# First attention of an eight-core transformer kernel: the values of the unit two back stand directly behind the scores, are read out of PSUM one step sooner, and GpSimd waits for VectorE in the normalising

## The chip, the cores and the metric

The kernel runs on the 8 cores of one Trainium2 chip, each with its own share of the batch (2 of 16 sequences) and no traffic between cores. The metric is the device time in microseconds of the slowest core, a median over runs. A core has TensorE (PE: matmuls; its weight loads are shown as PEld), VectorE (DVE), ScalarE (ACT), GpSimd (POOL) and SyncE (SP, which here only issues transfers). Each engine runs its own instructions in the order in which they were written and waits only on semaphores. A matmul's result lands in one of eight PSUM banks, from which VectorE or ScalarE must read it out.

## The reference

Three attention layers and an MLP, all in float32. The change lies in the first attention alone:

```python
def _L0_xattn_ref(z1ss, u1ss, Wqkv0, Wqkv1, Winj0, Winj1, Wo, bo, r_w_bias):
    D_MODEL, N_HEAD, D_HEAD = 128, 16, 64
    ...                                   # w_heads: projections of z1ss and u1ss, added
    q, k, v = jnp.split(w_heads, 3, axis=1)
    ...
    rq = q + r_w_bias[None, :, :, None]
    score = jnp.einsum('bndi,bndj->bnij', rq, k) * SCALE
    prob = jax.nn.softmax(score, axis=-1)
    attn_vec = jnp.einsum('bnij,bndj->bndi', prob, v)
    attn_vec = attn_vec.reshape(bsz, N_HEAD * D_HEAD, qlen)
    attn_out = jnp.einsum('od,bdl->bol', Wo, attn_vec) + bo[None, :, None]
    x = attn_out + z1ss
    m = jnp.mean(x, axis=1, keepdims=True)
    var = jnp.var(x, axis=1, keepdims=True)
    return (x - m) * jax.lax.rsqrt(var + LN_EPS)

x = _L0_xattn_ref(x, ctx_2048, ...)       # (16, 128, 256)
x = _L1_xattn_ref(x, ctx_2048, ctx_2048, ...)   # two cross attentions and an MLP on x
```

## The kernel before, in words

The first attention runs over 16 units, one per step s of a loop that every engine has in its own program. A unit is one batch entry b (of 2) and one pair of heads p (of 8): s = 2p + b. The two heads of a pair are called A and B (x = 0, 1 in the code). Even steps have b = 0, odd ones b = 1. Matmuls that need float32 precision are done in three passes on a high and a low part of each operand ("split").

The work of a unit u is spread over three steps:

- Step u: TensorE makes the scores of both heads (`scores0`, L968, banks SB). VectorE takes the negated maximum of each row (L801, nmaxA and nmaxB). ScalarE takes the exps with their sums (L569, pA and pB; each is an ACTIVATE and a read of the accumulator). VectorE takes the reciprocals of the sums (L810) and scales pA in two instructions (L814); GpSimd scales pB in one (L441), as soon as the second reciprocal is there.
- Step u+1: TensorE transposes pA and pB (`transposes0`, L983, banks TB).
- Step u+2: VectorE copies the transposed half A to SBUF (`pt_a`, L725, pTA), ScalarE the half B (`pt_b`, L517, pTB); TensorE multiplies them with the values (`weighted0`, L998, bank AVB).

When both units of a pair are in AVB, ScalarE reads the bank out as a high part (`av_high`, L522, av_hi), VectorE as a low part (`av_low`, L720, av_lo), and TensorE multiplies them with the output weights (`out_product0`, L146 to L148 with av_lo and av_hi), adding up in one bank over the pairs.

In between TensorE makes the projections for later pairs, one or two per step (`project`, L146 to L148; their order stands in the table SELF_STEPS, 3 projections of the second attention among them), whose results ScalarE and VectorE evacuate (`evac`: q0h, k0h, v0_sb or k_sb; q0l, k0l or v_sb), and all of ScalarE, VectorE and GpSimd split the weights that arrive (`split`: L477, L690, L417). In step 11 VectorE also makes c_lo (L821).

The order within a step is written out by hand. TensorE before: scores of s, first projection, transposes of s-1, values of s-2, second projection if there is one, output product of pair p-2 in even steps from p = 2 on. Two waits matter: the scores of s wait for both exps of s-1, since the banks SB are the same ones (`pe.wait_ge(exp0_done, 2 * s)`), and the values of an even unit wait until AVB has been read out by both engines.

VectorE before: copy pTA of s-2, in even steps the read-out av_lo of pair p-2, the two maxima, evacuation, split, reciprocals, scaling of pA. ScalarE before: copy pTB of s-2, in even steps the read-out av_hi of pair p-2, evacuation, split, exps.

After the loop a "bridge" does the last transposes, values and output products, with projections of the second attention between them.

Of the kernel before, what the change touches and what calls it, by code (L numbers as in the profile page):

```python
# [32 lines left out]
PAIRS = 8  # L33
# [123 lines left out]
def build(nc, d, out):  # L157
    with ExitStack() as ctx:
# [243 lines left out]
        def _(pool):  # L402
# [31 lines left out]
            for s in range(UNITS):  # L434
                p, b = divmod(s, 2)
                for piece in SPLIT_SELF.get(s, []):
                    split(piece)

                pool.wait_ge(rec0_done, 2 * s + 2)
                factor = rsum[1][:, b, :].rearrange("p (i o) -> p i o", o=1).to_broadcast([P, 2, L])  # L440
                pool.tensor_tensor(probs[1][b][:], probs[1][b][:], factor, ALU.mult).then_inc(normB_done, 1)  # L441
                if s == SHIFT_STEP - 2:
                    pool.wait_ge(shift_rows_in, 32)
                    pool.tensor_tensor(shift_diff, shift_rows, shift_off, ALU.subtract).then_inc(shift_ready, 1)
                if s == 4:
                    bias_k(0)
# [14 lines left out]
        def _(act):  # L461
# [57 lines left out]
            def av_high(p):  # L519
                act.wait_ge(av0_done, 2 * p + 2)  # L520
                wait(act, w0_done, p)
                act.activation(av_hi[:], AVB[:], ACT.Copy).then_inc(av0_hi_ready, 1)  # L522
# [29 lines left out]
            for s in range(UNITS):  # L552
                p, b = divmod(s, 2)
                if p >= 1:
                    pt_b(s - 2)
                if b == 0 and p >= 2:
                    av_high(p - 2)
                for job in SELF_STEPS[s - 1] if s else []:
                    if job[0] in ("q0", "k0"):
                        evac(job)  # L560
                for piece in SPLIT_SELF.get(s, []):
                    split(piece)
                for x in range(2):
                    act.wait_ge(max0_done, 2 * s + x + 1)
                    if p >= 1:

                        act.wait_ge(t0_done, 2 * (s - 2) + x + 1)
                    for it in range(2):
                        ins = act.activation(probs[x][b][:, it, :], SB[x][:, L * it:L * it + L], ACT.Exp,  # L569
                                             bias=nmax[x][:, b, it:it + 1], accum_out=sums[x][:, b, it:it + 1])  # L570
                    ins.then_inc(exp0_done, 1)
# [12 lines left out]
            split_next = iter(SPLIT_BRIDGE)  # L584
            evac_next = iter(job for job in BRIDGE if job[0] == "K")
            pt_b(UNITS - 2)
            av_high(PAIRS - 2)
            pt_b(UNITS - 1)
            split(next(split_next))
            av_high(PAIRS - 1)  # L590
# [86 lines left out]
        def _(dve):  # L677
# [115 lines left out]
            for s in range(UNITS):  # L793
                p, b = divmod(s, 2)
                if p >= 1:
                    pt_a(s - 2)
                if b == 0 and p >= 2:
                    av_low(p - 2)
                for x in range(2):
                    dve.wait_ge(s0_done, 2 * s + x + 1)  # L800
                    dve.tensor_reduce(nmax[x][:, b, :], SB[x][:].rearrange("p (i j) -> p i j", i=2), AX_X, ALU.max,  # L801
# [3 lines left out]
                        evac(job)  # L805
                for piece in SPLIT_SELF.get(s, []):
                    split(piece)
                for x in range(2):
                    dve.wait_ge(exp0_done, 2 * s + x + 1)
                    dve.reciprocal(rsum[x][:, b, :], sums[x][:, b, :]).then_inc(rec0_done, 1)  # L810
# [13 lines left out]
            split_next = iter(SPLIT_BRIDGE)  # L824
            evac_next = iter(job for job in BRIDGE if job[0] == "V")
            pt_a(UNITS - 2)
            av_low(PAIRS - 2)
            pt_a(UNITS - 1)
            evac(next(evac_next))
            split(next(split_next))  # L830
# [80 lines left out]
        def _(pe):  # L911
# [157 lines left out]
            for s in range(UNITS):  # L1069
                p, b = divmod(s, 2)  # L1070
                scores0(s)
                for job in SELF_STEPS[s][:1]:
                    project(job)
                if s:
                    transposes0(s - 1)
                if p >= 1:
                    weighted0(s - 2)
                for job in SELF_STEPS[s][1:]:
                    project(job)
                if b == 0 and p >= 2:  # L1080
                    out_product0(p - 2)
                if s == UNITS - 4:
                    pe.wait_ge(c_lo_ready, 1)
# [174 lines left out]
```

## Time and profile before

| | |
|---|---|
| median of 3 runs | 263.75 us (263.26 to 264.31) |
| the profiled execution | 265.28 us, span of its slowest core 263.5 us |
| spans of its cores | 260.9 to 263.5 us |
| mean granted TensorE clock, cores 0 to 3 / 4 to 7 | 0.971 / 0.990 (medians) |
| busy: TensorE, VectorE, ScalarE, GpSimd | 250.5, 197.4, 189.5, 97.2 us |
| loop of the first attention | 19.1 us (first scores) to 104.95 us (last transposes) |

The profiled execution is one run of the program; its own time is compared with its own trace, and the median with other medians. A busy share is an average over all stages. Within a stage the question is which engine's instructions stand without a gap, and, where there is a gap, what ended it. All rows are of the slowest core, core 2.

### The profile page before, as it was taken

The numbers are of one execution on the slowest core, as the hardware profiler recorded it, in microseconds if no ns is written. First come the engines' busy times: TensorE is split into PE (matmuls) and PEld (weight loads), VectorE is DVE, ScalarE is ACT, GpSimd is POOL, SyncE is SP. The second block draws the span as 40 slices with busy tenths as digits, with TensorE's granted clock in tenths as the row PEclk, the third lists the DMA queues.
The fourth block names the chain that finished last, engine by engine and source line by source line (L and its number), as shares of the span: only waits on it lengthen the run. The fifth ranks groups of instructions, "written<-read, shape, count | busy, mean of one in ns | idle before, by whom it ended". The sixth has DMA issues, their size and how long they took to land.

```text
span 263.5 us, 5724 instructions; the slowest of 8 cores (260.9 to 263.5 us)
## 1 busy us (share of the span) xinstructions
PE 250.5 (95%) x1966; PEld 224.9 (85%) x1966; DVE 197.4 (75%) x449; ACT 189.5 (72%) x493; POOL 97.2 (37%) x82
## 2 busy tenths in 40 slices
PE   6599999999999998999999999999989999999896
PEld 5588977787778676779899999999979999998795
DVE  1459998879788998549667878986846789986632
ACT  4469885878667885656887788955678889965480
POOL 1375454335132553422652223442625254510100
PEclk9688999999999999999999999999899989999999
DMA  6988244742120234162584632544734255800001
GB/s 154 261 211 234 85 133 124 96 94 87 75 74 9 80 104 137 27 215 80 152 243 96 167 144 85 162 162 94 143 123 162 81 180 165 96 2 0 2 1 40
DMA packets 10076, 30.18 MB, mean 115 GB/s; under 512 B 1120, under 2 KB 2880, under 8 KB 10048
## 3 DMA queue, kind: packets, MB, share of 16 engines
q1 hardware_dynamic: 9616, 28.25, 38.6%
q10 hardware_dynamic: 432, 1.57, 2.8%
q8 instruction: 16, 0.26, 0.4%
q14 instruction: 12, 0.10, 0.1%
HBM read 29.54 MB, written 0.28 MB: 113 GB/s over the span
## 4 chain that ended last, share of the span: by engine, by line
PE 67%; DVE 14%; ACT 9%; issue 6%; DMA 3%; SPq 0%; ACTq 0%; DVEq 0%
PE bank L146 16%; PE bank L148 13%; PE bank L147 13%; PE bank L998 5%; PE bank L968 5%; PE bank L983 4%; PE bank L1124 4%; PE bank L1043 4%; PE bank L1034 3%; DMA u_raw<-in_u 3%; DVE pA L814 2%; ACT v_sb L628 2%; ACT pB L569 1%; ACT long_hi L477 1%; DVE v_sb L715 1%
## 5 line engine op out<-in xcount | busy, mean ns | idle before, releaser
L417 POOL TENSOR_TENSOR short_lo<-raw,short_hi 128x576 fp32r<-128x576 f32 (+1 forms) x34 | 48.7, 1435 | 62.5 <-ACT short_hi L477 62.5
L417 POOL TENSOR_TENSOR long_lo<-raw,long_hi 128x576 fp32r<-128x576 f32 x17 | 25.6, 1504 | 42.7 <-ACT long_hi L477 42.6
L477 ACT ACTIVATE short_hi<-raw 128x1024 fp32r<-128x1024 f32 (+1 forms) x34 | 34.2, 1010 | 2.8 <-DMA raw<-in_w_halves 2.8
L628 ACT ACTIVATE v_sb<-bank,c_nmax 128x129 f32<-128x129 f32 x64 | 22.9, 364 | 14.8 <-DVE c_nmax L874 14.3
L690 DVE TENSOR_TENSOR short_lo<-raw,short_hi 128x448 fp32r<-128x448 f32 (+1 forms) x34 | 25.6, 753 | 3.5 <-ACT short_hi L477 3.5
L441 POOL TENSOR_TENSOR pB<-pB,rsumB 128x512 f32<-128x512 f32 x16 | 17.1, 1068 | 29.7 <-DVE rsumB L810 29.7
L569 ACT ACTIVATE pA<-bank,nmaxA 128x256 f32<-128x256 f32 x32 | 14.9, 470 | 12.8 <-DVE nmaxA L801 12.4
L146 PE MATMUL bank<-q0h,long_hi 128*128 128x256 f32 x64 | 20.9, 327 | 1.8 <-DVE v_sb L715 1.4
L814 DVE TENSOR_SCALAR pA<-pA,rsumA 128x256 f32<-128x256 f32 x32 | 22.1, 732 | 0.0
L777 DVE TENSOR_SCALAR v_sb<-v_sb,c_rsum 128x128 f32<-128x128 f32 x64 | 20.5, 361 | 1.1
L504 ACT ACTIVATE k_sb<-bank,small 128x256 f32<-128x256 f32 x32 | 13.4, 474 | 9.9 <-PE bank L148 9.7
L1124 PE MATMUL bank<-k_sb,v_sb 128*128 128x129 f32 x128 | 20.1, 280 | 0.2
L1043 PE MATMUL bank<-v_sb 128*128 128x128 f32 x128 | 19.8, 277 | 0.0
L146 PE MATMUL bank<-c_lo,short_hi 128*128 128x256 f32 x64 | 19.4, 303 | 0.0
L146 PE MATMUL bank<-long_lo,av_hi 128*128 128x256 f32 x64 | 18.6, 291 | 0.2 <-DVE av_lo L765 0.2
L146 PE MATMUL bank<-short_lo,c_hi 128*128 128x256 f32 x64 | 18.7, 292 | 0.0
L871 DVE COPY v_sb<-bank 128x256 f32<-128x256 f32 x32 | 13.5, 423 | 6.5 <-PE bank L1034 6.4
L622 ACT ACTIVATE av_hi<-bank,small 128x256 fp32r<-128x256 f32 x32 | 15.2, 475 | 4.3 <-PE bank L1043 4.3
L147 PE MATMUL bank<-c_hi,short_lo 128*128 128x256 f32 x64 | 18.2, 285 | 0.0
L147 PE MATMUL bank<-q0h,long_lo 128*128 128x256 f32 x64 | 18.2, 285 | 0.0
L148 PE MATMUL bank<-q0h,long_hi 128*128 128x256 f32 x64 | 18.2, 285 | 0.0
L765 DVE SCALAR_TENSOR_TENSOR av_lo<-bank,small,av_hi 128x256 fp32r<-128x256 f32 x32 | 15.3, 478 | 3.9 <-ACT av_hi L622 3.6
(162 smaller groups left out, 888.1 us busy)
## 6 DMA issues: line engine op xcount, KB each, us to landing
raw<-in_w SPq DMA_DIRECT2D x47, 512.0 KB, 3.9
raw<-in_w_halves SPq DMA_DIRECT2D x4, 256.0 KB, 5.6
v_sb<-shift_dram ACTq DMA_DIRECT2D x2, 512.0 KB, 6.2
u_raw<-in_out_biases SPq DMA_DIRECT2D x6, 128.0 KB, 8.7
shift<-shift_dram SPq DMA_DIRECT2D x1, 512.0 KB, 7.7
shift<-shift_dram ACTq DMA_DIRECT2D x1, 512.0 KB, 6.7
X<-in_x SPq DMA_DIRECT2D x1, 256.0 KB, 2.8
u_raw<-in_u SPq DMA_DIRECT2D x1, 256.0 KB, 6.7
```

The costliest lines, as they stand in the source:

```text
L146: pe.matmul(out, w_hi, m_lo, start=start, stop=False, skip_group_check=skip)
L147: pe.matmul(out, w_lo, m_hi, start=False, stop=False, skip_group_check=skip)
L148: return pe.matmul(out, w_hi, m_hi, start=False, stop=stop, skip_group_check=skip)
L417: pool.tensor_tensor(lo[:, cut], raw_of(piece)[:, cut], hi[:, cut].bitcast(F32), ALU.subtract).then_inc(split_lo_pool, 1)
L477: act.activation(hi[:, cut], raw_of(piece)[:, cut], ACT.Copy).then_inc(split_hi_act, 1)
L569: ins = act.activation(probs[x][b][:, it, :], SB[x][:, L * it:L * it + L], ACT.Exp, bias=nmax[x][:, b, it:it + 1], accum_out=sums[x][:, b, ...
L628: ins = act.activation(cp[u % 3][:, b, :], SB[u % 2][:, 256 * b:256 * b + P + 1], ACT.Exp, bias=c_nmax[:, u % 3, b:b + 1], accum_out=c_sum ...
L690: dve.tensor_tensor(lo[:, cut], raw_of(piece)[:, cut], hi[:, cut].bitcast(F32), ALU.subtract).then_inc(split_lo_dve, 1)
L777: ins = dve.tensor_scalar(row, row, c_rsum[:, i, b:b + 1], None, ALU.mult)
L814: ins = dve.tensor_scalar(row, row, rsum[0][:, b, it:it + 1], None, ALU.mult)
L1043: ins = pe.matmul(weighted(u)[:, P * b:P * b + P], v_sb[:, b, P * (h - 3):P * (h - 3) + P], cpT[u % 2][:, b, :], start=True, stop=True)
L1124: ins = pe.matmul(SB[u % 2][:, 256 * b:256 * b + P + 1], q_sb[u % 2][:, b, :], k_sb[:, h - 1, b, :], start=True, stop=True)
```

## The change

Four edits, all in the first attention:

1. GpSimd waits, before it scales pB of a step, until VectorE has scaled pA of that step.
2. On TensorE the values of unit s-2 stand directly behind the scores of s, ahead of the first projection and of the transposes of s-1.
3. ScalarE reads pair p-1 out (`av_high`) in the odd step 2p+1, behind evacuation and split and ahead of the exps. Before it read pair p-2 out at the head of the even step 2p. A pair is so read out one step sooner.
4. VectorE does the same with `av_low`, behind its split and ahead of the reciprocals.

The bridge loses the two read-outs of the last pair but one. No instruction that computes is added or removed.

```diff
--- before.py
+++ after.py
@@ -437,6 +437,8 @@
                     split(piece)
 
                 pool.wait_ge(rec0_done, 2 * s + 2)
+
+                pool.wait_ge(normA_done, s + 1)
                 factor = rsum[1][:, b, :].rearrange("p (i o) -> p i o", o=1).to_broadcast([P, 2, L])
                 pool.tensor_tensor(probs[1][b][:], probs[1][b][:], factor, ALU.mult).then_inc(normB_done, 1)
                 if s == SHIFT_STEP - 2:
@@ -553,13 +555,13 @@
                 p, b = divmod(s, 2)
                 if p >= 1:
                     pt_b(s - 2)
-                if b == 0 and p >= 2:
-                    av_high(p - 2)
                 for job in SELF_STEPS[s - 1] if s else []:
                     if job[0] in ("q0", "k0"):
                         evac(job)
                 for piece in SPLIT_SELF.get(s, []):
                     split(piece)
+                if b == 1 and p >= 1:
+                    av_high(p - 1)
                 for x in range(2):
                     act.wait_ge(max0_done, 2 * s + x + 1)
                     if p >= 1:
@@ -584,7 +586,6 @@
             split_next = iter(SPLIT_BRIDGE)
             evac_next = iter(job for job in BRIDGE if job[0] == "K")
             pt_b(UNITS - 2)
-            av_high(PAIRS - 2)
             pt_b(UNITS - 1)
             split(next(split_next))
             av_high(PAIRS - 1)
@@ -794,8 +795,6 @@
                 p, b = divmod(s, 2)
                 if p >= 1:
                     pt_a(s - 2)
-                if b == 0 and p >= 2:
-                    av_low(p - 2)
                 for x in range(2):
                     dve.wait_ge(s0_done, 2 * s + x + 1)
                     dve.tensor_reduce(nmax[x][:, b, :], SB[x][:].rearrange("p (i j) -> p i j", i=2), AX_X, ALU.max,
@@ -805,6 +804,8 @@
                         evac(job)
                 for piece in SPLIT_SELF.get(s, []):
                     split(piece)
+                if b == 1 and p >= 1:
+                    av_low(p - 1)
                 for x in range(2):
                     dve.wait_ge(exp0_done, 2 * s + x + 1)
                     dve.reciprocal(rsum[x][:, b, :], sums[x][:, b, :]).then_inc(rec0_done, 1)
@@ -824,7 +825,6 @@
             split_next = iter(SPLIT_BRIDGE)
             evac_next = iter(job for job in BRIDGE if job[0] == "V")
             pt_a(UNITS - 2)
-            av_low(PAIRS - 2)
             pt_a(UNITS - 1)
             evac(next(evac_next))
             split(next(split_next))
@@ -1069,12 +1069,12 @@
             for s in range(UNITS):
                 p, b = divmod(s, 2)
                 scores0(s)
+                if p >= 1:
+                    weighted0(s - 2)
                 for job in SELF_STEPS[s][:1]:
                     project(job)
                 if s:
                     transposes0(s - 1)
-                if p >= 1:
-                    weighted0(s - 2)
                 for job in SELF_STEPS[s][1:]:
                     project(job)
                 if b == 0 and p >= 2:
```

TensorE in step 5, from the last matmul of its scores on; before:

```order
L968 MATMUL bank<-k0h,q0h 128x256 x2
L146 MATMUL bank<-z_lo,short_hi 128x256
L147 MATMUL bank<-z_hi,short_lo 128x256
L148 MATMUL bank<-z_hi,short_hi 128x256
L146 MATMUL bank<-u_lo,short_hi 128x256
```

and now:

```order
L968 MATMUL bank<-k0h,q0h 128x256 x2
L998 MATMUL bank<-pTA,v_sb 64x256
L998 MATMUL bank<-pTB,v_sb 64x256
L998 MATMUL bank<-pTA,v_sb 64x256
L998 MATMUL bank<-pTB,v_sb 64x256
L146 MATMUL bank<-z_lo,short_hi 128x256
L147 MATMUL bank<-z_hi,short_lo 128x256
```

The four matmuls with the values (L998) have moved from behind projection and transposes to directly behind the scores; the projection (L146 to L148) follows them.

ScalarE from the end of step 4 into step 6 (v0_sb, q0h1 and k0h0 are evacuations, bank6 is AVB, pTB1 and pTB0 the copies of units 3 and 4, pA1 and pB1 the exps of step 5); before:

```order
L496 ACTIVATE v0_sb<-bank1 128x512
L517 ACTIVATE pTB1<-bank5 128x512
L491 ACTIVATE q0h1<-bank0,small 128x512
L569 ACTIVATE pA1,sumsA<-bank2,nmaxA 128x256 x2
L569 ACTIVATE pB1,sumsB<-bank3,nmaxB 128x256 x2
L517 ACTIVATE pTB0<-bank5 128x512
L522 ACTIVATE av_hi<-bank6 128x512
L493 ACTIVATE k0h0<-bank1 128x512
```

and now:

```order
L498 ACTIVATE v0_sb<-bank1 128x512
L519 ACTIVATE pTB1<-bank5 128x512
L493 ACTIVATE q0h1<-bank0,small 128x512
L524 ACTIVATE av_hi<-bank6 128x512
L571 ACTIVATE pA1,sumsA<-bank2,nmaxA 128x256 x2
L571 ACTIVATE pB1,sumsB<-bank3,nmaxB 128x256 x2
L519 ACTIVATE pTB0<-bank5 128x512
L495 ACTIVATE k0h0<-bank1 128x512
```

The read-out av_hi has moved from behind the exps of step 5, in step 6, to ahead of them (line numbers are two higher in the changed kernel).

VectorE from the last evacuation of step 5 to the maxima of step 6; before:

```order
L700 SCALAR_TENSOR_TENSOR q0l<-bank,small,q0h 128x512
L810 RECIPROCAL rsumA<-sumsA 128x2
L810 RECIPROCAL rsumB<-sumsB 128x2
L814 TENSOR_SCALAR pA<-pA,rsumA 128x256 x2
L725 COPY pTA<-bank 128x512
L720 TENSOR_TENSOR av_lo<-bank,av_hi 128x512
L801 TENSOR_REDUCE nmaxA<-bank 128x2
```

and now:

```order
L701 SCALAR_TENSOR_TENSOR q0l<-bank,small,q0h 128x512
L721 TENSOR_TENSOR av_lo<-bank,av_hi 128x512
L811 RECIPROCAL rsumA<-sumsA 128x2
L811 RECIPROCAL rsumB<-sumsB 128x2
L815 TENSOR_SCALAR pA<-pA,rsumA 128x256 x2
L726 COPY pTA<-bank 128x512
L800 TENSOR_REDUCE nmaxA<-bank 128x2
```

The read-out av_lo has moved from ahead of the maxima of step 6 to ahead of the reciprocals of step 5. The copy pTA still stands behind the scaling of pA.

## Rows read from the trace of the kernel before

**Rows 1.** The page, section 1: busy us of each engine (share of the span), instructions.

```profile
PE 250.5 (95%) x1966; PEld 224.9 (85%) x1966; DVE 197.4 (75%) x449; ACT 189.5 (72%) x493; POOL 97.2 (37%) x82
```

**Rows 2.** Busy by window: length, PE, PEld, DVE, ACT, POOL, clock, DMA.

```profile
28.80:82.40 53.60, 53.60 (x437) 42.26 (x436) 45.71 (x91) 41.13 (x117) 20.80 (x20) 1.00 0.36 92
82.40:105.00 22.60, 21.44 (x181) 16.87 (x180) 20.93 (x41) 18.06 (x51) 10.57 (x9) 1.00 0.29 94
```

**Rows 3.** Timeline, TensorE, step 5: start us, us, instruction.

```profile
43.63 0.40 PE L146 MATMUL bank<-av_lo,long_hi 128*128 128x512 f32 x1
...
44.43 0.39 PE L968 MATMUL bank<-k0l,q0h 64*128 64x256 f32 x2
...
45.12 0.28 PE L968 MATMUL bank<-k0h,q0h 64*128 64x256 f32 x2
...
45.34 0.39 PE L146 MATMUL bank<-z_lo,short_hi 128*128 128x256 f32 x1
...
46.88 0.60 PE L983 MATMUL bank<-small,pA 128*128 128x128 f32 x4
...
47.84 0.43 PE L998 MATMUL bank<-pTA,v_sb 128*64 128x256 f32 x1
...
48.54 0.38 PE L998 MATMUL bank<-pTA,v_sb 128*64 128x256 f32 x1
...
48.86 0.39 PE L968 MATMUL bank<-k0l,q0h 64*128 64x256 f32 x2
```

**Rows 4.** Timeline of the same step, the other engines.

```profile
45.44 0.69 DVE L801 TENSOR_REDUCE nmaxA<-bank 128x2 f32<-128x512 f32 x1 [0.90 <-PE bank L968]
...
46.16 0.47 ACT L569 ACTIVATE pA<-bank,nmaxA 128x256 f32<-128x256 f32 x1 [1.64 <-DVE nmaxA L801]
...
47.88 0.22 ACT L569 ACTIVATION_READ_ACCUMULATOR pB<-bank,nmaxB 128x1 f32 x1
...
48.21 1.38 DVE L814 TENSOR_SCALAR pA<-pA,rsumA 128x256 f32<-128x256 f32 x2
...
48.38 1.06 POOL L441 TENSOR_TENSOR pB<-pB,rsumB 128x512 f32<-128x512 f32 x1 [4.23 <-DVE rsumB L810]
...
48.97 0.60 ACT L522 ACTIVATE av_hi<-bank 128x512 fp32r<-128x512 f32 x1 [0.39 <-PE bank L998]
...
49.47 0.59 ACT L493 ACTIVATE k0h<-bank 128x512 fp32r<-128x512 f32 x1
...
49.51 0.68 DVE L725 COPY pTA<-bank 128x512 f32<-128x512 f32 x1
```

**Rows 5.** Timeline, scores of steps 13 and 14, and the exp before the latter.

```profile
87.76 0.38 PE L968 MATMUL bank<-k0l,q0h 64*128 64x256 f32 x2
...
92.00 0.21 ACT L569 ACTIVATION_READ_ACCUMULATOR pB<-bank,nmaxB 128x1 f32 x1
...
92.35 0.39 PE L968 MATMUL bank<-k0l,q0h 64*128 64x256 f32 x2
```

**Rows 6.** Instructions of line 814: duration ns min/median/max, first and last start us.

```profile
L814 DVE TENSOR_SCALAR pA<-pA,rsumA x32: 331/732/1133, 22.9 to 103.1; 128x256 f32<-128x256 f32 x32
```

**Rows 7.** Timeline, GpSimd beside VectorE's copy, step 15.

```profile
98.98 1.43 POOL L417 TENSOR_TENSOR short_lo<-raw,short_hi 128x576 fp32r<-128x576 f32 x1 [0.17 <-ACT short_hi L477]
...
99.48 0.67 DVE L725 COPY pTA<-bank 128x512 f32<-128x512 f32 x1
```

**Rows 8.** Timeline, a split in step 3 and c_lo at the end of step 11.

```profile
33.46 1.08 ACT L477 ACTIVATE short_hi<-raw 128x1024 fp32r<-128x1024 f32 x1
...
83.11 0.68 DVE L821 TENSOR_TENSOR c_lo<-c_raw,c_hi 128x512 fp32r<-128x512 f32 x1
```

**Rows 9.** Timeline, last scores, copy pTA and last transposes.

```profile
97.64 0.39 PE L968 MATMUL bank<-k0l,q0h 64*128 64x256 f32 x2
...
104.13 0.68 DVE L725 COPY pTA<-bank 128x512 f32<-128x512 f32 x1
...
104.95 0.63 PE L983 MATMUL bank<-small,pA 128*128 128x128 f32 x4 [0.97 <-DVE pTA L725]
```

## The prediction

> **What bounds the kernel now.** I read the page's busy shares first: TensorE is busy 95% of the span, VectorE 75%, ScalarE 72%, GpSimd 37% [rows 1]. A share over the whole span does not say what the edited stage is worth, so I read the busy time by windows of the first attention next. From 28.8 to 82.4 us TensorE is busy 53.60 of 53.60 us; from 82.4 to 105.0 it is busy 21.44 of 22.60 [rows 2]. So in the stage that is changed the critical engine has 1.16 us of true idle time, nearly all of it just ahead of the last pair of transposes. That is the first thing to see: whatever the change gives VectorE, TensorE can hand back hardly more than this; but it can lose any amount, because its instructions run in order and the change moves one of them ahead of work that needs nothing.
>
> Then the timeline of one odd step, s=5, engine by engine. TensorE [rows 3]: scores at 44.43, projection from 45.34, transposes from 46.88, values from 47.84, next scores at 48.86. In pieces: scores 0.91, projection 1.54, transposes 0.96, values 1.02, together 4.43 us. An even step adds the output product (43.63 to 44.43, 0.80) from p=2 on, so it is at least 5.23. The other engines in the same step [rows 4]: the maximum of half A starts 1.01 after the scores, the first exp 1.73 after them, and the last exp's accumulator read ends at 47.88+0.22=48.10, which is 1.94 after the first exp. The next scores wait for that; where they really do, they start some 0.13 behind it (92.00+0.21=92.21 to 92.35) [rows 5]. So the exps ask for 1.73+1.94+0.13=3.80 us per step, TensorE for 4.43: the exp loop has 0.63 us of slack in an odd step and more in an even one. That slack is what the change draws on.
>
> **The GpSimd wait.** Each step VectorE scales half A in two instructions. One takes 331 ns, the other up to 1133 [rows 6], and 1133 is what is left over after GpSimd's 1067 ns on half B, which starts 0.17 after the first [rows 4]. With GpSimd held back until both are done, I take both at the pitch of the first, 0.25 us: the copy of the transposed half A then starts 0.50 after the scaling instead of 1.30 (48.21 to 49.51). VectorE gains 0.80 us in each of 16 steps, 12.8 us of its time, and by rows 2 nearly none of it is on the path. GpSimd's half B ends 0.11 + 0.58 (two scalings) + 0.15 (a hand-over as before it, 0.17) + 1.07 = 1.91 us after the exps instead of 0.28 + 1.07 = 1.35; behind it in its queue stands the next step's split, and the transposes that read half B come over 3.4 us after the exps in every step but the last. Cost nothing there. Half B now runs beside the copy out of PSUM: at 98.98 GpSimd runs 1.43 us, and the copy from 99.48 takes 0.67 like every other one [rows 7]. So I take no cost for that; the bound above is the 0.80 that a scaling pays, and it is a rival below.
>
> **Values directly behind the scores.** In step s the values of unit s-2 stood behind the projection and the transposes, 3.41 us after the scores began; now they stand 0.91 after. They need both copies of the transposed halves, and VectorE makes the first only after it has scaled half A of the step before. Count from e, the end of the exps of step s-1: scaling starts at e+0.11 (48.10 to 48.21), the copy at e+0.61, and TensorE can use it 0.82 after its start (104.13 to 104.95) [rows 4, 9]: e+1.43. If the scores started as early as they may, at e+0.13, they end at e+1.04. TensorE then stands 0.40 us, with the projection, which waits for nothing, queued behind. This happens only in a step whose scores wait for the exps; where TensorE comes 0.4 us or more after them it costs nothing. Before, none of steps 1 to 12 was of that kind. The next edit makes some so.
>
> **Reading out a step sooner.** Pair q is now read out of PSUM in step 2q+3, on ScalarE ahead of the exps, and it needs the values that TensorE has just been given in that same step. In an odd step: values start 0.91 after the scores, ScalarE's read-out 1.13 after their start (47.84 to 48.97) and holds ScalarE 0.50 (48.97 to 49.47) [rows 3, 4]. The exps then start at 0.91+1.13+0.50=2.54 instead of 1.73, and the next scores are due at 2.54+1.94+0.13=4.61, against 4.43 of TensorE's own work. That is +0.18 us, and it leaves the next even step exactly in the state that costs 0.40. VectorE's half of the read-out (0.60) lies beside the exps: nothing. Even steps lose the read-out from their head, but the exps were not late there.
>
> Which steps pay? Odd ones: 5, 7 and 11, 0.18 each, 0.54. Step 9 has a second projection and 1.5 us of slack: nothing. Step 13 already took 4.59 (87.76 to 92.35) [rows 5]: 0.02. Step 3 has a 1.08 us split on ScalarE [rows 8] behind a copy that now can't start before the step does; I put 0.20 more on it, 0.38. Sum 0.94. Even ones after them: 4, 6, 8 and 14, 0.40 each, 1.60; and step 12, where VectorE has c_lo (83.11 to 83.71, 0.60) between scaling and copy [rows 8], 1.00. Sum 2.60. Together 3.54 us added. In steps 2, 9 and 10 there is slack enough.
>
> **What comes back.** In the last step the scores start at 97.64 and the final transposes at 104.95, 7.31 later [rows 9]. They waited for VectorE, which had 1.30 of scaling, an evacuation and a copy ahead of the maximum. Now step 14 leaves VectorE time, so the exps start 2.54 after the scores and end at 4.48; scaling, copy and hand-over bring half A to 4.48+0.11+0.50+0.82=5.91, TensorE's own work to 4.43+1.54=5.97, and half B by GpSimd to 4.48+0.11+0.58+0.15+1.07+0.14=6.53, where TensorE would want it at 6.40. So 6.10 against 7.31: 1.21 us back. The exps are late by the read-out here too, or it would be more.
>
> Sum: +0.94 +2.60 -1.21 = +2.33 us. The profiled execution took 265.28 (span 263.5), so 267.6 for it; the median of the three runs, 263.75, is 1.5 lower for the same work, and gives 266.1. Behind the stage TensorE stays packed (95% of the span), so nothing later swallows it.
>
> **The unseen transition.** No row shows values straight behind scores. The nearest: scores to projection costs 0.22 from start to start (45.12 to 45.34), values to scores 0.32 (48.54 to 48.86), where a pair of matmuls otherwise has a pitch of 0.12 [rows 3]. So leaving scores costs 0.10 and leaving values 0.20, and I take 0.10 for the new one, which the removed step from transposes to values balances: nothing net. From both sides: 0.20 more in the six odd steps that hang on the exps, +1.2; or one transition saved in the seven even steps from 2 to 14 at 0.10 to 0.20, mid 0.15, -1.05. The latter has a rule on its side. The Trainium skill (TensorEngine Tiling (Array Packing), Key Properties) says that a change of tiling mode drains TensorE; scores are tiled by rows, values by columns, the rest not, and an even step goes from four changes to three. By that rule the sum would be +1.3 in place of +2.3. I keep the rows' balance, since the trace shows no price for one change alone.
>
> **Rivals.**
> A, the other side: no new waits, only the gain. It decides on one point: when ScalarE can begin the read-out in an odd step. At 2.04 after the scores (0.91+1.13) the exps bind; at 1.86 (1.73+0.63-0.50) they just fit; at 1.46, another 0.40 sooner, the next step's copy is in time too, 3.54 falls to nothing, and -1.21 (with -1.05 of transitions, -2.3) is left: 262.5 down to 261.5. For it: VectorE is 0.80 freer per step, and the slack of 0.63 is nearly what the read-out asks. Against: the read-out hangs on TensorE, not on VectorE. Chance 0.11.
> B, nearly even: the 0.18 never shows (it is the difference of two sums of rows) and the transitions save 1.05, but the copies are still late at 0.40: 2.33-0.54-1.05=+0.7, 264.5. Chance 0.25.
> C, the price is higher: the new transition at its upper bound, +1.2, and more of the splits in the way of the exps: about +3.8, 267.5. Chance 0.09.
> D, the wait doesn't do what it says: half B, moved, blocks the copy as it did the scaling. Then the copy is 0.80 later in the five even steps and the gain goes: 2.33+4.0+1.2=+7.5, 271. Rows 7 speak against it. Chance 0.03.
> The forecast, +1.4 to +3.7, has 0.52.
>
> **Numbers.** What this kernel's measurement tells from no change is about 0.5%, 1.3 us. Forecast, C and D are slower: 0.64. B is mostly within 0.5%, less a tail on either side: 0.24. A with that tail: 0.12 faster. Range 262.9 to 268.0: it takes in B, the forecast and C, and leaves out most of A and D.
>
> **What would show it.** In the changed profile: both scalings near 0.33, GpSimd's half B starting behind them (if not, D or no effect); TensorE idle in front of the values in steps 4, 6, 8, 12 and 14, released by the copy pTA, longest in 12; the first exp of steps 5, 7 and 11 released by the read-out av_hi, some 2.5 after the scores; scores to scores 4.6 in those steps; the final transposes about 6.1 after the last scores. If TensorE is still busy 53.6 of 53.6 us there, the steps of 3.54 are wrong and A holds.

## The result, and the profile after

The changed kernel took 264.93 us (median of 11 runs, 264.5 to 265.44), the kernel before 263.66 on the same chips (11 runs, 263.26 to 264.8). The ratio is 1.0045, 95% interval 1.0033 to 1.0056: 1.2 us slower. That is at the edge of what I had called no change (0.5%, 1.3 us) and about half of the 2.3 us that the prediction summed up. The profiled execution of after took 265.17 us, with a span of 263.4 on the slowest core; before had 265.28 and 263.5. Two single executions are too coarse to show 1.2 us, so the reading goes by the stage that was edited. In some executions a group of cores shows a lower granted clock and the time is some per cent longer; medians and ratios here leave such an execution out (one of 265.86 us in experiment 9).

First the page (busy us, share of the span, instructions), to be held against [rows 1]:

```profile
PE 247.8 (94%) x1966; PEld 223.4 (85%) x1966; DVE 190.1 (72%) x449; ACT 189.8 (72%) x493; POOL 96.8 (37%) x82
```

VectorE lost 7.3 us of work (197.4 to 190.1), and nothing got faster by it. TensorE runs the same 1966 matmuls. The windows of the first attention say where it waits now (columns as in [rows 2]):

```profile
28.80:82.40 53.60, 52.00 (x426) 41.66 (x424) 40.25 (x88) 40.52 (x114) 19.99 (x19) 1.00 0.36 89
82.40:105.00 22.60, 21.09 (x182) 17.10 (x181) 19.25 (x42) 18.44 (x54) 10.93 (x9) 1.00 0.28 95
```

TensorE was busy 53.60 of 53.60 us there and is now busy 52.00: waits of 1.6 us have appeared. The granted clock is 1.00 in all four rows, so none of it is clock.

The GpSimd wait does what it says. The scalings of half A (duration ns min/median/max), the grouped line of GpSimd's half B, and one step's rows (start us, us, instruction, idle before it and what ended it):

```profile
L815 DVE TENSOR_SCALAR pA<-pA,rsumA x32: 333/348/355, 23.0 to 103.7; 128x256 f32<-128x256 f32 x32
...
L443 POOL TENSOR_TENSOR pB<-pB,rsumB 128x512 f32<-128x512 f32 x16 | 16.9, 1059 | 39.7 <-DVE pA L815 39.7
...
48.78 0.60 DVE L815 TENSOR_SCALAR pA<-pA,rsumA 128x256 f32<-128x256 f32 x2
49.29 0.69 DVE L726 COPY pTA<-bank 128x512 f32<-128x512 f32 x1
49.52 1.04 POOL L443 TENSOR_TENSOR pB<-pB,rsumB 128x512 f32<-128x512 f32 x1 [6.29 <-DVE pA L815]
```

The slow scaling of 1133 ns [rows 6] is gone: all 32 take 333 to 355. Scaling to copy is 0.51 us, where it was 1.30. The copy keeps its 0.69 beside GpSimd.

The same step 5 and the head of step 6, TensorE and ScalarE, to be read against [rows 3, 4]:

```profile
44.20 0.39 PE L968 MATMUL bank<-k0l,q0h 64*128 64x256 f32 x2
...
45.11 0.43 PE L998 MATMUL bank<-pTA,v_sb 128*64 128x256 f32 x1
...
46.24 0.60 ACT L524 ACTIVATE av_hi<-bank 128x512 fp32r<-128x512 f32 x1 [1.95 <-PE bank L998]
46.74 0.47 ACT L571 ACTIVATE pA<-bank,nmaxA 128x256 f32<-128x256 f32 x1
...
48.44 0.23 ACT L571 ACTIVATION_READ_ACCUMULATOR pB<-bank,nmaxB 128x1 f32 x1
...
48.81 0.38 PE L968 MATMUL bank<-k0l,q0h 64*128 64x256 f32 x2
...
50.08 0.40 PE L998 MATMUL bank<-pTA,v_sb 128*64 128x256 f32 x1 [0.29 <-issue]
```

Values stand 0.91 after the scores (44.20 to 45.11). The read-out follows at 2.04 after the scores (46.24) and the exp at 2.54 (46.74), to the hundredth what the prediction had. The step is 4.61 long (44.20 to 48.81) instead of 4.43. In step 6 the values start 1.27 after the scores (48.81 to 50.08) instead of 0.91: they wait 0.36 for the copy of 49.29, and the projection waits behind them. TensorE's row shows only "0.29 <-issue" for it. That it is the copy is read from the times (its 0.69 end at 49.98), and experiment 2 bears it out: with a later copy the wait grows by as much.

The last step, against [rows 9]:

```profile
98.93 0.39 PE L968 MATMUL bank<-k0l,q0h 64*128 64x256 f32 x2
...
103.50 0.60 DVE L815 TENSOR_SCALAR pA<-pA,rsumA 128x256 f32<-128x256 f32 x2
104.01 0.68 DVE L726 COPY pTA<-bank 128x512 f32<-128x512 f32 x1
104.24 1.04 POOL L443 TENSOR_TENSOR pB<-pB,rsumB 128x512 f32<-128x512 f32 x1 [2.88 <-DVE pA L815]
104.84 0.63 PE L983 MATMUL bank<-small,pA 128*128 128x128 f32 x4
...
105.33 0.66 PE L983 MATMUL bank<-small,pB 128*128 128x128 f32 x4
```

Scores to last transposes are 5.91 us, 7.31 before.

From such rows I took every step's length, scores to scores, on three cores of each kernel whose granted clock is 1.00 from the first scores on (they agree to 0.03 us). On cores 0 to 3 of the kernel before the clock is lower in the first steps (0.81 from 24 to 29 us on core 2), and the stage is 0.7 to 1.1 us longer there, nearly all of it in steps 0 to 2. Us:

| step | 2 | 3 | 4 | 5 | 6 | 7 | 8 | 9 | 10 | 11 | 12 | 13 | 14 | last part |
|---|---|---|---|---|---|---|---|---|---|---|---|---|---|---|
| before | 4.42 | 4.42 | 6.71 | 4.43 | 6.71 | 4.43 | 6.71 | 6.00 | 5.31 | 4.43 | 5.31 | 4.60 | 5.30 | 7.32 |
| after | 4.42 | 4.68 | 7.18 | 4.61 | 6.89 | 4.60 | 6.89 | 5.81 | 5.12 | 4.60 | 6.09 | 4.60 | 5.53 | 5.92 |

("Last part" is scores of step 15 to the last transposes.) From the first scores to the last transposes the stage takes 84.86 us before and 85.64 after, +0.8 us. The measured 1.2 us hold 0.4 more, which only in part can be placed (below). Steps 9 and 10, in which nothing waits in either kernel, are 0.19 us *shorter* after. This the prediction did not have.

### The profile page after: what moved, and what is told of

It reads as the page before. It is cut to its first block, busy times and chain, and to the rows that moved or that the text cites. A ratio compares the mean times of both kernels' runs of the same rounds, so it can differ in the third digit from the quotient of the medians.

```text
span 263.4 us, 5740 instructions; the slowest of 8 cores (260.3 to 263.4 us)
## 1 busy us (share of the span) xinstructions
PE 247.8 (94%) x1966; PEld 223.4 (85%) x1966; DVE 190.1 (72%) x449; ACT 189.8 (72%) x493; POOL 96.8 (37%) x82
## 4 chain that ended last, share of the span: by engine, by line
PE 64%; DVE 12%; ACT 11%; issue 8%; DMA 2%; SPq 0%; ACTq 0%; DVEq 0%
PE bank L146 15%; PE bank L148 13%; PE bank L147 13%; PE bank L998 6%; PE bank L968 5%; PE bank L983 4%; PE bank L1124 3%; DMA u_raw<-in_u 2%; ACT v_sb L629 2%; PE bank L1043 2%; PE bank L1034 2%; ACT av_hi L623 2%; DVE av_lo L766 2%; DVE v_sb L778 1%; DVE short_lo L691 1%
## 5 line engine op out<-in xcount | busy, mean ns | idle before, releaser
L443 POOL TENSOR_TENSOR pB<-pB,rsumB 128x512 f32<-128x512 f32 x16 | 16.9, 1059 | 39.7 <-DVE pA L815 39.7
L691 DVE TENSOR_TENSOR short_lo<-raw,short_hi 128x448 fp32r<-128x448 f32 (+1 forms) x34 | 28.1, 828 | 2.5 <-ACT short_hi L479 2.4
L146 PE MATMUL bank<-q0h,long_hi 128*128 128x256 f32 x64 | 20.9, 326 | 2.5 <-DVE v_sb L716 2.3
L800 DVE TENSOR_REDUCE nmaxA<-bank 128x2 f32<-128x512 f32 x16 | 11.0, 689 | 15.5 <-PE bank L968 15.5
L778 DVE TENSOR_SCALAR v_sb<-v_sb,c_rsum 128x128 f32<-128x128 f32 x64 | 21.4, 376 | 1.1
L998 PE MATMUL bank<-pTA,v_sb 128*64 128x256 f32 x64 | 17.1, 389 | 2.4 <-DVE pTA L726 1.2
L146 PE MATMUL bank<-c_lo,short_hi 128*128 128x256 f32 x64 | 19.1, 299 | 0.0
L146 PE MATMUL bank<-short_lo,c_hi 128*128 128x256 f32 x64 | 18.8, 294 | 0.0
L146 PE MATMUL bank<-long_lo,av_hi 128*128 128x256 f32 x64 | 18.4, 288 | 0.2 <-DVE av_lo L766 0.2
L147 PE MATMUL bank<-short_hi,c_lo 128*128 128x256 f32 x64 | 18.3, 286 | 0.0
L148 PE MATMUL bank<-short_hi,c_hi 128*128 128x256 f32 x64 | 18.3, 286 | 0.0
L148 PE MATMUL bank<-q0h,long_hi 128*128 128x256 f32 x64 | 18.1, 283 | 0.0
```

What stands on the lines that cost most here:

```text
L146: pe.matmul(out, w_hi, m_lo, start=start, stop=False, skip_group_check=skip)
L147: pe.matmul(out, w_lo, m_hi, start=False, stop=False, skip_group_check=skip)
L148: return pe.matmul(out, w_hi, m_hi, start=False, stop=stop, skip_group_check=skip)
L691: dve.tensor_tensor(lo[:, cut], raw_of(piece)[:, cut], hi[:, cut].bitcast(F32), ALU.subtract).then_inc(split_lo_dve, 1)
L778: ins = dve.tensor_scalar(row, row, c_rsum[:, i, b:b + 1], None, ALU.mult)
L998: ins = pe.matmul(AVB[64 * x:64 * x + 64, L * b:L * b + L], v0_sb[:, b, jt, col:col + 64], probsT[x][b][:, jt, :], start=(jt == 0), stop=( ...
```

## The experiments

Nine kernels. A ratio is to the kernel before on the same chip. The kernel before took 263.92 us beside experiments 1, 2, 5 and 6, 263.73 beside 3, 4, 7 and 8, and 264.05 beside 9; its stage is 84.86 us long.

**1. The GpSimd wait alone.**

```diff
 pool.wait_ge(rec0_done, 2 * s + 2)
+pool.wait_ge(normA_done, s + 1)
```

> The kernel before with the GpSimd wait alone. Theory (each term stands by itself): TensorE is packed until step 12, so nothing there; step 13 loses its 0.16 us wait for the exps; the last transposes come 1.35 us earlier after the last scores (7.32 to about 6.0, where TensorE's own work ends), since VectorE scales 0.8 faster twice in that chain. Together -1.5 us, ratio 0.994. Rival 1 (the wait frees VectorE only off the path): 0, last transposes still 7.3 behind the last scores. Rival 2 (half B, 0.6 us later, becomes the late one): last transposes at 6.4 or later, -0.9 or less.

262.29 us against 263.92: 0.9937 (0.9923 to 0.995). The stage is 1.60 us shorter (83.26): 1.40 in the last part, 0.19 in step 13, all other steps unchanged. So the first of the change's four edits is a gain by itself. Its last transposes and what follows them, values in this kernel, show a row pair that matters later (its slowest core; start us, us):

```profile
102.23 0.60 PE L984 MATMUL bank<-small,pB 128*128 128x128 f32 x4
102.76 0.43 PE L999 MATMUL bank<-pTA,v_sb 128*64 128x256 f32 x1
```

0.53 from the second group of transposes to the values, as in before.

**2. The whole change without the GpSimd wait.**

```diff
 pool.wait_ge(rec0_done, 2 * s + 2)
-pool.wait_ge(normA_done, s + 1)
```

> The changed kernel without the GpSimd wait (values behind scores and the read-out a step sooner kept). Theory: the copy of half A comes 0.8 us later behind the exps, so TensorE's wait ahead of the values grows from 0.36 to about 1.17 in steps 6, 8 and 14, from 0.65 to 1.4 in 4, from 0.96 to 1.8 in 12, +4.0, and the last transposes +0.75: about 4.8 us above the changed kernel, 5.7 above the kernel before, ratio 1.022. Rival (the wait matters only at the end): +0.75 above the changed kernel.

269.74 us: 1.0218 (1.0205 to 1.0232). The wait is worth more in the changed order (4.8 us between the medians) than in the old one (1.6), because there the copy is on TensorE's path. One even step, VectorE and TensorE:

```profile
49.06 1.38 DVE L813 TENSOR_SCALAR pA<-pA,rsumA 128x256 f32<-128x256 f32 x2
50.37 0.68 DVE L724 COPY pTA<-bank 128x512 f32<-128x512 f32 x1
...
49.09 0.39 PE L966 MATMUL bank<-k0l,q0h 64*128 64x256 f32 x2
...
51.14 0.40 PE L996 MATMUL bank<-pTA,v_sb 128*64 128x256 f32 x1 [1.07 <-issue]
```

The values start 2.05 after the scores: 1.14 of waiting instead of 0.36. The difference, 0.78, is the 0.8 that the second scaling loses beside GpSimd. That the total came out as expected is in part chance: the stage is 5.1 us longer than in after on five cores and 6.6 on cores 1, 3 and 4. In step 12 TensorE stands 1.74 us ahead of the values on all of them; on these three the granted clock is lower afterwards (core 4: 0.50 from 88.0 to 89.5 us, the lower of the two levels, 1.2 GHz; core 0: 1.00), and the step takes 8.4 us instead of 6.9.

**3. Values behind the scores and the GpSimd wait, the read-out where it was.** The edit on TensorE, against the kernel before; the wait is that of experiment 1.

```diff
 scores0(s)
+if p >= 1:
+    weighted0(s - 2)
 for job in SELF_STEPS[s][:1]:
     project(job)
 if s:
     transposes0(s - 1)
-if p >= 1:
-    weighted0(s - 2)
```

> The changed kernel with both read-outs back at the head of the even step (GpSimd wait and values directly behind the scores kept). Theory (the read-out had to move with the values): exps in odd steps are on time again, so odd steps return to 4.42; but in an even step the values of an even unit overwrite the bank that is only then read out, copy pTB, av_hi and av_lo one behind the other from the end of the transposes, so TensorE waits about 1.1 us behind the scores in 4, 6, 8 and 14 and about 1.6 in 12, and not in 10. With the transitions (-1.4) and the end (-1.35): about +3.2 us on the kernel before, ratio 1.012. Rival (the earlier read-out is what costs in the changed kernel): odd steps 0.8 us cheaper in sum, no new wait, about -0.2 us, ratio 0.999.

266.19 us against 263.73: 1.0094 (1.0076 to 1.0112), a little under what was expected. Odd steps are back at 4.42, so the +0.18 of after is indeed the read-out ahead of the exps. Even steps cost more, 1.15 us of waiting, and one sees by what (VectorE and TensorE, step 6):

```profile
48.11 0.59 ACT L523 ACTIVATE av_hi<-bank 128x512 fp32r<-128x512 f32 x1
48.73 0.69 DVE L721 TENSOR_TENSOR av_lo<-bank,av_hi 128x512 fp32r<-128x512 f32 x1 [0.67 <-ACT av_hi L523]
49.57 0.40 PE L999 MATMUL bank<-pTA,v_sb 128*64 128x256 f32 x1 [1.09 <-DVE av_lo L721]
```

The values write the bank that the read-out of the pair before still empties. Moved without the read-out, the values cost more than with it: edits 2 to 4 belong together.

**4. In after, the low part of the context matrix made one step later.** Step 12 had the longest wait; VectorE makes `c_lo` there between scaling and copy; now it stands behind the copy `pt_a(s - 2)`.

```diff
+if s == CONTEXT_STEP + 1:
+    dve.wait_ge(c_hi_ready, 1)
+    dve.tensor_tensor(c_lo[:], c_raw[:], c_hi[:].bitcast(F32), ALU.subtract).then_inc(c_lo_ready, 1)
 for x in range(2):
...
-if s == CONTEXT_STEP:
-    dve.wait_ge(c_hi_ready, 1)
-    dve.tensor_tensor(c_lo[:], c_raw[:], c_hi[:].bitcast(F32), ALU.subtract).then_inc(c_lo_ready, 1)
```

> The changed kernel with VectorE making c_lo in step 12 behind the copy pTA instead of ahead of it. Theory (step 12 pays more than the others because c_lo stands before the copy): the copy comes 0.6 us sooner; ScalarE's own copy, behind c_hi and two small products, is then last at 1.6 us after the exps, so the wait in step 12 falls from 0.96 to about 0.6 us, step 12 from 6.09 to 5.73; every other step as in the changed kernel. Rival (something else in step 12): 6.09 stays.

A single run, so no interval: 263.77 us, where the kernel before has 263.73. Step 12 went from 6.09 to 5.69 (expected 5.73), no other step moved. The rows of after around it are the chain: `c_lo`, copy, values.

```profile
83.19 0.69 DVE L822 TENSOR_TENSOR c_lo<-c_raw,c_hi 128x512 fp32r<-128x512 f32 x1
83.79 0.68 DVE L726 COPY pTA<-bank 128x512 f32<-128x512 f32 x1
84.58 0.40 PE L998 MATMUL bank<-pTA,v_sb 128*64 128x256 f32 x1 [0.89 <-DVE pTA L726]
```

**5. The other way round: values at the step's end.** After gains 0.19 in steps 9 and 10, where nothing waits, and experiment 1 left these steps as they were, so it is not the freer VectorE. What is left is what stands next to what on TensorE: transposes followed by a projection or an output product instead of by values. Then values behind the second projection should gain the same without any of after's waits.

```diff
 if s:
     transposes0(s - 1)
-if p >= 1:
-    weighted0(s - 2)
 for job in SELF_STEPS[s][1:]:
     project(job)
 if b == 0 and p >= 2:
     out_product0(p - 2)
+if p >= 1:
+    weighted0(s - 2)
```

> The kernel before with one move on TensorE only: the values of s-2 stand last in the step, behind the second projection and the output product, so ahead of the next scores; no new wait, no other edit. Theory (the term that my sum set at nothing is the transition): transposes followed by an ordinary matmul take 0.79 and not 0.97, so each of the seven steps 4, 6, 8, 9, 10, 12, 14 is 0.18 us shorter, -1.26 us, ratio 0.995, even steps 5.31 to 5.13 and 6.71 to 6.53. Rival (the 0.18 of the changed kernel came with the freer VectorE or with values standing behind scores): step lengths as before, ratio 1.000.

A miss: 265.63 us, 1.0066 (1.0053 to 1.008), slower instead of faster. Steps 9 and 10 do gain their 0.18 (6.00 to 5.82, 5.31 to 5.13), 12 and 14 only 0.05, but 4, 6 and 8 lose 0.5 to 0.7. Step 6:

```profile
50.95 0.60 PE L983 MATMUL bank<-small,pB 128*128 128x128 f32 x4
51.18 0.68 DVE L704 SCALAR_TENSOR_TENSOR k0l<-bank,k0h 128x512 fp32r<-128x512 f32 x1
52.00 0.36 PE L146 MATMUL bank<-z_lo,short_hi 128*128 128x256 f32 x1 [0.45 <-DVE k0l L704]
```

The second projection needs a bank that VectorE empties with `k0l`. The values, 1.01 us long, had hidden that wait; the expectation had not asked who else waits behind the block that is moved.

**6. The same with the GpSimd wait** (the edits of 5 and 1 together), which makes VectorE 0.8 us earlier.

> Both: the GpSimd wait, and the values last in the step. Theory: the gains add, -1.5 -1.26 = -2.8 us, ratio 0.9895, no step waits for copy or exps. Rival (shorter steps eat the slack of the exps, 0.63 us in odd steps): some 0.2 us per step comes back in odd steps, -1.5 to -2.0.

261.83 us: 0.992 (0.9906 to 0.9934). Steps 9, 10, 12 and 14 take 5.82, 5.13, 5.12 and 5.11, as in after or shorter. In 4, 6 and 8 some 0.18 of the wait for the bank is left, as much as the new neighbour saves, which is why it falls short of what was expected.

**7. And VectorE's half of the read-out moved behind `k0l`** in even steps. The edit on top of those of 6:

```diff
-if b == 0 and p >= 2:
-    av_low(p - 2)
 for x in range(2):
...
 for job in SELF_STEPS[s - 1] if s else []:
     if job[0] in ("q0", "k0"):
         evac(job)
+if b == 0 and p >= 2:
+    av_low(p - 2)
```

> GpSimd wait and values last in the step, and VectorE's read-out av_lo in even steps behind the maxima and the evacuation instead of ahead of them. Theory (in steps 4, 6 and 8 the second projection waits for its bank, which VectorE empties behind av_lo and the maxima): transposes to projection fall from 0.97 to 0.79 in these three steps, 6.70 to 6.52, -0.55 us against the same kernel without this; -1.5 -1.26 = -2.8 us on the kernel before, ratio 0.9895. Rival (the wait is another one, the transition itself): 6.70 stays, ratio 0.992.

261.55 us: 0.9922 (0.9908 to 0.9937). Steps 4, 6 and 8 fall from 6.70 to 6.52, as expected. But steps 10 and 12, which have no second projection, rise from 5.13 and 5.12 to 5.46 and 5.51: there the output product stands directly behind the transposes and waits for `av_lo`. The stage is 82.63 us long against 82.45 in 6, and the expected 0.9895 was missed. Step 10:

```profile
73.55 0.68 DVE L721 TENSOR_TENSOR av_lo<-bank,av_hi 128x512 fp32r<-128x512 f32 x1
...
73.62 0.60 PE L984 MATMUL bank<-small,pB 128*128 128x128 f32 x4
74.29 0.50 PE L146 MATMUL bank<-av_lo,long_hi 128*128 128x512 f32 x1
```

**8. Two values blocks in a row, in odd steps only.** If a change of neighbour costs, half as many should cost less. Here the values come last only in odd steps, both units of the pair in a row; the GpSimd wait and the later `av_low` of 7 are kept.

```diff
-if p >= 1:
-    weighted0(s - 2)
...
 if b == 0 and p >= 2:
     out_product0(p - 2)
+if b == 1 and p >= 1:
+    weighted0(s - 3)
+    weighted0(s - 2)
```

> GpSimd wait, av_lo later, and both units of a pair multiplied with the values one behind the other at the end of the odd step, none in even steps. Theory (only changes between kinds of matmul cost, and two blocks of values in a row save one more): two steps 6 and 7 take 10.83 together instead of 11.14, steps 10 and 11 9.43 instead of 9.74; six pairs, -1.85, with -1.5 of the wait -3.3 us, ratio 0.987. Rival (short even steps of 4.1 us run into the exps, 3.8 after the scores at best, and the read-out): even steps 10, 12 and 14 wait, no better than -2.4, 0.991.

261.12 us: 0.9901 (0.9883 to 0.9919). The stage is 81.91 us long (2.95 less than before). A pair of blocks takes 1.88 us; two single ones take 2 x 1.01 = 2.02. The ratio missed the expected 0.987 and is near the rival's 0.991, but not for the rival's reason: steps 10 and 12 take 4.45 because they wait for `av_lo` as in 7, and step 14, as short as they are meant to be, does not wait (4.08). The exps do bind in step 2, which now holds neither values nor output product: it takes 3.81 us, the length that the prediction gave for a step that hangs on the exps (3.80).

**9. Both together, with VectorE's read-out later only in the even steps that have two projections.**

```diff
-if b == 0 and p >= 2:
+if b == 0 and p >= 2 and len(SELF_STEPS[s]) < 2:
     av_low(p - 2)
...
+if b == 0 and p >= 2 and len(SELF_STEPS[s]) == 2:
+    av_low(p - 2)
```

> As values_in_pairs, but av_lo stands behind the evacuation only in the even steps with a second projection (4, 6, 8), and at the head of the others. Theory (in values_in_pairs the output products of 10 and 12 waited 0.33 us for av_lo, the second projections of 4, 6, 8 no longer for their bank): steps 10 and 12 fall from 4.45 to 4.12, all others stay, -0.66 us against values_in_pairs in the first attention, -3.6 against the kernel before, ratio 0.987 to 0.988. Rival (the exps bind in so short a step): steps 10 and 12 stay above 4.3, ratio 0.990.

260.37, 260.68 and 261.01 us against 264.05: 0.9866 (0.9846 to 0.9887), as expected, and faster than both kernels. The stage is 81.41 us long. Steps 10 and 12 take 4.15, where 4.12 was expected, and step 14 has risen from 4.08 to as much. Its first window, the scores behind step 2, and step 10 (scores, projection, transposes, output product, next scores):

```profile
28.80:82.40 53.60, 53.27 (x449) 43.77 (x448) 42.08 (x95) 42.93 (x120) 21.57 (x21) 1.00 0.32 92
...
31.85 0.39 PE L971 MATMUL bank<-k0l,q0h 64*128 64x256 f32 x2 [0.33 <-ACT pB L570]
...
70.91 0.39 PE L971 MATMUL bank<-k0l,q0h 64*128 64x256 f32 x2
...
71.81 0.39 PE L146 MATMUL bank<-z_lo,short_hi 128*128 128x256 f32 x1
...
73.35 0.60 PE L986 MATMUL bank<-small,pA 128*128 128x128 f32 x4
73.78 0.60 PE L986 MATMUL bank<-small,pB 128*128 128x128 f32 x4
74.14 0.48 PE L146 MATMUL bank<-av_lo,long_hi 128*128 128x512 f32 x1
...
75.06 0.38 PE L971 MATMUL bank<-k0l,q0h 64*128 64x256 f32 x2
```

TensorE is busy 53.27 of 53.60 us; the missing 0.33 is the wait for the exps at the end of step 2. In step 10 the last exp is read out 0.15 us ahead of the next scores, so there the exps only just bind: taking more work out of the even steps would gain little.

## Why the prediction was half right

The sign was right, and each wait appeared where it was said, released by what was said. The size was off by a factor of two, and nearly all of that is one term, a saving on TensorE that the prediction took at nothing.

**The GpSimd wait.** Pitch of the scalings, start of the copy, the copy not slowed: as predicted. VectorE's saving was not the 12.8 us written down. The scaling rows do lose 12.4 us in sum (22.1 to 9.7), but VectorE's splits grow by 3.4 us in all (36.2 to 39.6), the more of them running beside GpSimd's, the scaling v_sb of the second attention grows by 0.9, and several other rows by 0.1 or 0.2 each: 7.3 are left. This has one consequence on the path, in step 4, below.

**Values behind the scores.** Predicted 0.40 in steps 4, 6, 8 and 14, and 1.00 in 12, together 2.60. Measured (start of the values less 0.91): 0.65, 0.36, 0.36, 0.42 and 0.96, together 2.75. Step 4 is the odd one: there the scaling comes 0.39 after the exps instead of 0.11, because VectorE's split and GpSimd's meet and the read-out that stands behind them is late.

**Read-out a step sooner.** Predicted 0.18 in 5, 7 and 11, 0.38 in 3 and 0.02 in 13, together 0.94. Measured 0.18, 0.18, 0.17, 0.26 and 0.00: 0.79. The 0.20 added for the split in step 3 was too much; the difference of two sums that rival B doubted was exact. Experiment 3 confirms it from the other side.

**What comes back.** Predicted 1.21; the last part is 1.40 shorter. I had put it at 6.10, by half B; but the first group of transposes reads half A alone and starts with it at 5.91, just what the prediction had for the copy, and half B keeps only the second group, by 0.06 (104.84 to 105.33 where 0.43 is the pitch). Experiment 1 gives the same 1.40.

**The unseen transition: this is the step that failed.** The prediction took it at nothing. It reckoned that leaving the scores for the values costs what leaving them for a projection costs, and that what the removed step from transposes to values saves is used up by it. The first half holds: the scores' block is 0.91 long before either. The second does not follow: that 0.91 was already in the sum, so nothing new is paid, and the saving at the old place stays. TensorE in step 6 of before, then of after:

```profile
51.70 0.60 PE L983 MATMUL bank<-small,pB 128*128 128x128 f32 x4
52.23 0.43 PE L998 MATMUL bank<-pTA,v_sb 128*64 128x256 f32 x1
...
53.24 0.39 PE L146 MATMUL bank<-z_lo,short_hi 128*128 128x256 f32 x1
```

```profile
52.58 0.60 PE L983 MATMUL bank<-small,pA 128*128 128x128 f32 x4
53.02 0.60 PE L983 MATMUL bank<-small,pB 128*128 128x128 f32 x4
53.38 0.36 PE L146 MATMUL bank<-z_lo,short_hi 128*128 128x256 f32 x1
```

From the second group of transposes to what follows: 0.53 to values, 0.36 to a projection. With the 0.44 of the first group the block takes 0.97 and 0.79 (0.80 in the rows here), a saving of 0.18. It is had in every full step whose transposes now stand ahead of an ordinary product: 4, 6, 8, 9, 10, 12 and 14, seven of them, 7 x 0.18 = 1.26 us. The other steps have scores behind the transposes, which takes 0.97 as values did, and save nothing. In step 15 the copy ends last, and the saving goes into the wait for it. The prediction's bound also had seven steps, but the even ones from 2 to 14; step 2 saves nothing and the odd step 9 does, so that its count came out right by luck.

The corrected sum: +2.75 +0.79 -1.40 -1.26 = +0.88, where the stage shows +0.8. The prediction had this saving as a bound (-1.05, seven steps at 0.15) and as a part of rival B, and judged it away: "I keep the rows' balance, since the trace shows no price for one change alone". It did show one. In step 1 of before no values exist yet, and a second projection stands straight behind the transposes. On core 2, the slowest, and then on core 5:

```profile
26.62 0.70 PE L983 MATMUL bank<-small,pB 128*128 128x128 f32 x4
27.05 0.40 PE L146 MATMUL bank<-z_lo,short_hi 128*128 128x256 f32 x1
...
24.45 0.60 PE L983 MATMUL bank<-small,pB 128*128 128x128 f32 x4
24.84 0.35 PE L146 MATMUL bank<-z_lo,short_hi 128*128 128x256 f32 x1
```

On core 2 it hides because the granted clock was lower there (0.81 from 24 to 29 us). On core 5 it was 1.00: 0.39 from the second group to the projection, where 0.53 leads to values, and 0.82 for the block instead of 0.97. The 0.15 is near the 0.18 measured, and would have made the prediction's sum about +1.3.

One price of the prediction was misread besides. It took leaving values at 0.20, from 0.32 to the next scores less a pitch of 0.12. But the pairs of values come every 0.21 us themselves (48.33 to 48.54 in step 5 of before), so that 0.11 is left, as much as for leaving scores.

The Trainium skill (TensorEngine Tiling (Array Packing), Key Properties) says that a change of tiling mode drains TensorE. Steps 4, 6, 8, 9, 10, 12 and 14 go from four such changes to three, step 2 and the odd steps from 3 to 13 but 9 keep three, and the prediction's sentence for it came to +1.3 in place of +2.3. The rows agree in direction, with a size of 1.26 instead of 1.05. They agree in the steps that save, and in that scores (tiled by rows) to values (tiled by columns) is no dearer than scores to an untiled product: it is one change either way. Experiments 5, 6, 8 and 9 show the same 0.18 in kernels with other orders.

**The rivals.** A (no new waits) fell: the read-out starts 2.04 after the scores, on the side where the exps bind. D fell with the copy's 0.69. C fell, its upper bound having the wrong sign. B named the right saving and nearly the right size of the whole (+0.7), but it also needed the 0.18 of the odd steps to vanish, and that came in full; the larger saving (0.21 more) and the last part (0.19 more) make up for it by chance.

**What stays open.** The stage explains 0.8 of 1.2 us. In the other kernels the time as a whole and the stage differ by between -0.2 and +0.4 us as well (wait_alone: -1.63 against -1.60; values at the end: +1.71 against +1.32). Behind the stage the kernels issue the same work, and its length follows the granted clock of the core: 157.2 to 157.7 us where the clock is 1.00 all the way from 180 to 200 us (with one core at 156.3), 158.4 us or more where it falls in between (0.83 from 190 to 200 us on core 2 of after, 158.6), whatever the kernel. A mean clock of 0.983 or less was had by 23 of the 88 cores in the 11 runs of after, and by 15 of 232 in the 29 runs of the kernel before whose cores are on record. Over all these cores the mean spans are 1.04 us apart (261.91 and 260.87); compared within four classes of equal mean clock they are 0.76 apart, about the stage's 0.8. So part of the 0.4 looks like clock. It is not shown, as those runs of the kernel before are from other chips, and why the clock falls more often in after stays open.

## What to carry to other kernels

When a block is moved on an in-order engine, price its borders by pairs: list which neighbours are parted and which are joined, and look up each pair in the trace, instead of giving every block a price for entering and one for leaving. Ask in the same breath what waits behind the block at its old place, because a block of 1 us hides waits of 1 us (experiment 5 lost by this what it gained at the borders). And take a compound change apart: here one edit alone gains 1.6 us in the stage, and the three others on top of it lose 2.4. The order that then suits TensorE lies the other way, with the values late and in pairs (0.9866), and it ends where the exps bind.

## What the runs showed of the hardware

- TensorE, 8 matmuls of transposes and what follows them: 0.97 us when values (128x64 tiles in two column groups) or scores (64x128 in two row groups) follow, 0.79 when a product on the whole array follows. Leaving scores costs the same for values as for a projection (0.91 for the block). Two values blocks in a row are 0.14 us cheaper than two apart.
- VectorE and GpSimd: a scaling of 128x256 from SBUF to SBUF takes 333 to 355 ns alone and up to 1133 with GpSimd's 1.06 us on half B beside it. The copy out of PSUM (0.68) and the maxima (0.67) are the same with and without GpSimd. A split, which reads two tiles of SBUF, takes 0.61 in the median row before, and 1.06 beside GpSimd's 1.43 us (core 2 of after):

```profile
50.84 1.43 POOL L417 TENSOR_TENSOR short_lo<-raw,short_hi 128x576 fp32r<-128x576 f32 x1 [0.27 <-ACT short_hi L479]
51.69 1.06 DVE L691 TENSOR_TENSOR short_lo<-raw,short_hi 128x448 fp32r<-128x448 f32 x1
```

- So a wait that makes GpSimd stand gave VectorE's scalings 0.8 us a step and cost nothing but longer splits: GpSimd was idle for 39.7 us ahead of half B in after, and only the second group of the last transposes, by 0.06 us, was late for it.
